# FFN bias moved into a per-batch row of the second product, its rounded part on GpSimd; positive parts of Q and K and the first layer norm's scaling on ScalarE

## The diff under test

With t the pre-activation without its bias and B the bias per feature, max(t + B, 0) = max(t, -B) + B. The kernel now forms max(t, -B), and the product of the missing B with W2 is taken from a row per batch, which takes the place of b2's row.

- GpSimd's add_bias (one chunk behind fraction) and ScalarE's act_high go; GpSimd forms the rounded max(t, -B) in one instruction, for chunk c-2, right after fraction of c. VectorE's act_low takes -B in place of 0.
- The row b2 - (-B) W2 of each batch is formed at the start by eight small products, goes through DRAM and is loaded once per batch. Its matmuls now follow the first product of each bank.
- positive_part (two VectorE instructions per 128 rows) becomes two ScalarE instructions behind the negative part.
- apply_a goes from VectorE to ScalarE as scale * x + bias; GpSimd forms the bias in two further small instructions of rstd_a. In a window it stands after sine of f = 1.

```diff
# GpSimd
 def rstd_a(H):
     stand_wait(gp, held, aggr_a, TPG * H + TPG)
+    stand_wait(gp, held, xn_a_s, TPG * H)
     gp.tensor_scalar(ve_a[:, :], mv_a[:, :, 1], 1.0, LN_EPS, ALU.mult, ALU.add).then_inc(ve_a_s, 1)
     ...
+    gp.tensor_scalar(nm_a[:, :], mv_a[:, :, 0], -1.0, None, ALU.mult).then_inc(nm_a_s, 1)
+    gp.tensor_tensor(nb_a[:, :], nm_a[:, :], rs_a[:, :], ALU.mult).then_inc(nb_a_s, 1)
-def add_bias(c, g, f):
+def act_high(c, g, f, few):
     stand_wait(gp, held, t_s, c + 1)
-    gp.tensor_scalar(wk[:, f % 4, :], wk[:, f % 4, :], 1.0, cur_f[:, g, FC + f:FC + f + 1],
-                     ALU.mult, ALU.add).then_inc(tb_s, 1)
+    if not few:
+        stand_wait(gp, held, f2_mm, c - 1)
+    gp.tensor_scalar(a_hi[:, f % 2, :], wk[:, f % 4, :], cur_f[:, g, FC + f:FC + f + 1], None,
+                     ALU.max).then_inc(ahi_s, 1)
 # in the window
     fraction(c, f)
+    if f > 1:
+        act_high(c - 2, g, f - 2, first and f < 4)
+    elif not first:
+        act_high(c - 2, 1 - g, FC - 2 + f, False)
     ...  rstd_b, add_exp_k
-    if f > 0:
-        add_bias(c - 1, g, f - 1)
-    elif not first:
-        add_bias(c - 1, 1 - g, FC - 1)
# ScalarE
+def apply_a(H, b, g):
+    act.wait_ge(nb_a_s, H + 1)
+    ...
+    for t in range(TPG):
+        act.activation(xn_a[:, t, :], xr[:, b % XR, g * TPG + t, :], ACT.Identity,
+                       scale=rs_a[:, t:t + 1], bias=nb_a[:, t:t + 1]).then_inc(xn_a_s, 1)
-def negative_part(H, t):
+def both_parts(H, t, b, g):
     ...
     act.activation(er[:, t, :], Q[t % 2][:, :], ACT.Relu, scale=-1.0).then_inc(relu_s, 1)
+    act.activation(q_ring[:, b % 2, g * TPG + t, :], Q[t % 2][:, 0:D], ACT.Relu).then_inc(qpos_s, 1)
+    ...
+    act.activation(kf[:, t, :], Q[t % 2][:, D:QK], ACT.Relu).then_inc(kpos_s, 1)
-def act_high(c, f, few):
-    act.wait_ge(tb_s, c + 1)
-    ...
-    act.activation(a_hi[:, f % 2, :], wk[:, f % 4, :], ACT.Relu).then_inc(ahi_s, 1)
 # in the window
     sine(c, f)
+    if f == 1 and do_a:
+        apply_a(H, bh, g)
# VectorE: apply_a and positive_part go
-def act_low(c, f):
+def act_low(c, g, f):
     dve.wait_ge(ahi_s, c + 1)
-    dve.scalar_tensor_tensor(out=a_lo[:, f % 2, :], in0=wk[:, f % 4, :], scalar=0.0,
-                             in1=a_hi[:, f % 2, :].bitcast(F32), op0=ALU.max,
+    dve.scalar_tensor_tensor(out=a_lo[:, f % 2, :], in0=wk[:, f % 4, :],
+                             scalar=cur_f[:, g, FC + f:FC + f + 1], in1=a_hi[:, f % 2, :].bitcast(F32), op0=ALU.max,
                              op1=ALU.subtract).then_inc(alo_s, 1)
# TensorE
-def ffn_down(c, G, f):
+def ffn_down(c, G, f, b=None):
     ...
     if f == 0:
         ...
-        for p in range(2):
-            pe.matmul(Y[p][:, :], ones2[:, :], b2_rows[:, :], start=True, stop=False)
+        pe.wait_ge(b2_rows_in, 16 * b + 16)
     for t in range(TPG):
         ...
+        if f == 0 and t % 2 == 1:
+            last = pe.matmul(Y[t // 2][:, :], ones2[:, :], b2_rows[:, b % 2, :], start=False, stop=False)
```

More of the change, by code:

```diff
@@ L56, in adaln_block @@
     out_v = out.rearrange("b (p t) d -> b p t d", p=P)
-    split_rows = nc.dram_tensor("split_rows", (BATCH, 2, QK + 2 * D), F32, kind="Internal").ap()
+    split_rows = nc.dram_tensor("split_rows", (BATCH, 2, QK + 4 * D), F32, kind="Internal").ap()
     full_rows = nc.dram_tensor("full_rows", (BATCH, 3, D), F32, kind="Internal").ap()
@@ L82, in adaln_block @@
         ones2 = sb("ones2", [2, P], F32R)
-        b2_rows = sb("b2_rows", [2, 2 * D], F32R)
+        b2_rows = sb("b2_rows", [2, 2, 2 * D], F32R)
         CW = 2 * FC + 2 * DC
@@ L99, in adaln_block @@
         rs_a = sb("rs_a", [P, TPG])
+        nm_a, nb_a = sb("nm_a", [P, TPG]), sb("nb_a", [P, TPG])
         xn_a = sb("xn_a", [P, TPG, D])
@@ L153, in adaln_block @@
         qk8 = nt[0:BATCH, 0, :]
-        b2f = qp[0:2, 0:2, :].rearrange("p t d -> p (t d)")
+        b2_8 = zv[0:BATCH, 3, :]
+        go2 = wk[0:BATCH, 3, 0:2 * D]
         c8, th_rows = nt[0:BATCH, 1, 0:D], nt[0:4 * FC, 1, D:D + P]
-        b2h = qk_rows[:, 1, :]
         stage_qkv = stage[:, 0:DC * QKV].rearrange("p (k n) -> p k n", k=DC)
@@ L174, in adaln_block @@
             sem(n) for n in ("turned", "ce_s", "silu_s", "mod_mm", "modT_s", "trig_s"))
-        bias_mm, b1_mm, rows_s, b2hi_s, b2_s = (sem(n) for n in ("bias_mm", "b1_mm", "rows_s", "b2hi_s", "b2_s"))
+        bias_mm, b1_mm, rows_s, b1_neg_s, bw_mm, b2_s = (
+            sem(n) for n in ("bias_mm", "b1_mm", "rows_s", "b1_neg_s", "bw_mm", "b2_s"))
         fixed_s, wqkv_hi_s, wqkv_lo_s, w1_hi_s, w1_lo_s, w2_hi_s, w2_lo_s = (
@@ L179, in adaln_block @@
         x_in, x_out0, x_out1 = sem("x_in"), sem("x_out0"), sem("x_out1")
[L180 to L184, removed]
+        qk_rows_in, o_rows_in, b2_rows_in, prep_rows_in, gb_in = (
+            sem(n) for n in ("qk_rows_in", "o_rows_in", "b2_rows_in", "prep_rows_in", "gb_in"))
+        cura_s, stat_a, aggr_a, ve_a_s, rs_a_s, nm_a_s, nb_a_s, xn_a_s = (
+            sem(n) for n in ("cura_s", "stat_a", "aggr_a", "ve_a_s", "rs_a_s", "nm_a_s", "nb_a_s", "xn_a_s"))
         tr_a, hT_hi_s, hT_lo_s = sem("tr_a"), sem("hT_hi_s"), sem("hT_lo_s")
@@ L196, in adaln_block @@
         tr_h, h2_hi_s, h2_lo_s = sem("tr_h"), sem("h2_hi_s"), sem("h2_lo_s")
-        curf_s, f1_mm, y_s, kr_s, fr_s, sn_s, t_s, tb_s, ahi_s, alo_s, f2_mm = (
-            sem(n) for n in ("curf_s", "f1_mm", "y_s", "kr_s", "fr_s", "sn_s", "t_s", "tb_s", "ahi_s", "alo_s", "f2_mm"))
+        curf_s, f1_mm, y_s, kr_s, fr_s, sn_s, t_s, ahi_s, alo_s, f2_mm = (
+            sem(n) for n in ("curf_s", "f1_mm", "y_s", "kr_s", "fr_s", "sn_s", "t_s", "ahi_s", "alo_s", "f2_mm"))
         z_s, y_out = sem("z_s"), sem("y_out")
@@ L273, in load_o_rows, with load_b2_rows @@
                 sp.dma_start(o_rows[:, :].bitcast(F32), split_rows[b, :, QK:QK + 2 * D]).then_inc(o_rows_in, 16)
+            def load_b2_rows(b):
+                sp.dma_start(b2_rows[:, b % 2, :].bitcast(F32),
+                             split_rows[b, :, QK + 2 * D:QK + 4 * D]).then_inc(b2_rows_in, 16)
             def load_prep_rows(b):
@@ L291, in _ @@
             sp.dma_start(full_rows.rearrange("b r d -> b (r d)"), full8).then_inc(rows_out, 16)
-            sp.wait_ge(b2_s, 2)
             sp.wait_ge(rows_out, 80)
@@ L306, in _ @@
             load_qk_rows(2)
+            sp.wait_ge(b2_s, 2)
+            sp.dma_start(split_rows[:, 0, QK + 2 * D:QK + 4 * D], sp_hi[:, 0:2 * D].bitcast(F32)).then_inc(rows_out, 16)
+            sp.dma_start(split_rows[:, 1, QK + 2 * D:QK + 4 * D], sp_lo[:, 0:2 * D].bitcast(F32)).then_inc(rows_out, 16)
+            sp.wait_ge(rows_out, 112)
+            load_b2_rows(0)
+            sp.wait_ge(b2_rows_in, 16)
+            load_b2_rows(1)
             sp.wait_ge(mg_s, 1)
@@ L327, in batch @@
                     load_gb(b + 1)
+                if left >= 2:
+                    sp.wait_ge(b2_rows_in, 16 * b + 32)
+                    load_b2_rows(b + 2)
                 sp.wait_ge(y_out, TPG * (G + 2))
@@ L370, in rstd_a @@
                 stand_wait(gp, held, aggr_a, TPG * H + TPG)
+                if not (isinstance(H, int) and H == 0):
+                    stand_wait(gp, held, xn_a_s, TPG * H)
                 gp.tensor_scalar(ve_a[:, :], mv_a[:, :, 1], 1.0, LN_EPS, ALU.mult, ALU.add).then_inc(ve_a_s, 1)
@@ L373, in rstd_a @@
                 gp.tensor_tensor(rs_a[:, :], ve_a[:, :], expo[:, :], ALU.pow).then_inc(rs_a_s, 1)
+                gp.tensor_scalar(nm_a[:, :], mv_a[:, :, 0], -1.0, None, ALU.mult).then_inc(nm_a_s, 1)
+                gp.wait_ge(nm_a_s, H + 1)
+                gp.wait_ge(rs_a_s, H + 1)
+                gp.tensor_tensor(nb_a[:, :], nm_a[:, :], rs_a[:, :], ALU.mult).then_inc(nb_a_s, 1)
             def rstd_b(J):
@@ L469, in window @@
                         add_exp_q(H - 1, b + LEAD - 1 if g == 0 else b + LEAD, 1 - g)
+            gp.wait_ge(rows_out, 112)
             windows(gp, window)
-            add_bias(GROUPS * FC - 1, 1, FC - 1)
+            act_high(GROUPS * FC - 2, 1, FC - 2, False)
+            act_high(GROUPS * FC - 1, 1, FC - 1, False)
             residual(GROUPS - 1, BATCH - 1, 1)
@@ L486, in _ @@
                               v.rearrange("(o n) -> o n", o=1).broadcast_to([BATCH, D])).then_inc(ld_rows, 16)
-            for i in range(2):
-                act.dma_start(b2f[:, i * D:(i + 1) * D],
-                              b2.rearrange("(o n) -> o n", o=1).broadcast_to([2, D])).then_inc(ld_b2, 16)
+            act.dma_start(b2_8, b2.rearrange("(o n) -> o n", o=1).broadcast_to([BATCH, D])).then_inc(ld_b2, 16)
             act.wait_ge(ld_qkv, 48)
             act.activation(wqkv_hi[:, :, :], stage_qkv, ACT.Copy).then_inc(wqkv_hi_s, 1)
+            def apply_a(H, b, g):
+                act.wait_ge(nb_a_s, H + 1)
+                if not (isinstance(H, int) and H == 0):
+                    act.wait_ge(tr_a, 2 * H)
+                for t in range(TPG):
```

(94 more changed lines are left out.)

## What the kernel has to compute

```python
h = layernorm(x) * (1 + ca) + sa
x = x + ga * (attention(h) @ Wo + bo)             # q, k = elu(.) + 1;  out = q (k^T v) / (q . sum k)
h = layernorm(x) * (1 + cb) + sb
hidden = h @ W1 + b1                              # 256 -> 1024
imag   = w_im * sin(theta + 0.1 * hidden)
phase  = cos(theta) * w_re + sin(theta) * w_im
a      = relu(hidden + 0.1 * phase * imag)
x = x + gb * (a @ W2 + b2)                        # 1024 -> 256
```

## The kernel as it stood

| | before |
|---|---|
| median of 3 runs (lowest to highest) | 860.88 us (847.86 to 861.38) |
| profiled execution, span | 858.4 us |
| TensorE matmul busy | 762.5 us (89%) |
| VectorE busy | 640.7 us (75%) |
| ScalarE busy | 422.1 us (49%) |
| GpSimd busy | 557.5 us (65%) |
| mean granted TensorE clock | 0.964 |

### One profiled run, no edit

How to read it: one execution, slowest core, us unless ns; L and a number is a source line. 1 busy time by engine, 2 the same in 40 slices (tenths; PEclk the granted TensorE clock), 3 DMA queues, 4 the chain that set the end, 5 groups by cost and what they waited for, 6 DMA issues and landing times. The chain is left out here.

```text
span 858.4 us, 13453 instructions
## 1 busy us (share of the span) xinstructions
PE 762.5 (89%) x4267; PEld 619.7 (72%) x4267; DVE 640.7 (75%) x1231; ACT 422.1 (49%) x682; POOL 557.5 (65%) x579
## 2 busy tenths in 40 slices
PE   6999698999798998989889997989989888888884
PEld 4767476877677876877768776877868777776764
DVE  4846775887969787697969788697868958676653
ACT  1434363656346464645536464454646553444442
POOL 2134365686667786576757776577856866778574
PEclk9989998999999998999999998999999999999999
DMA  4340000000200001000200002000000000000000
GB/s 174 120 150 13 0 1 1 13 26 1 81 7 32 1 15 64 12 25 0 80 0 12 25 0 80 12 25 0 31 0 12 24 1 32 2 24 7 25 26 24
DMA packets 9908, 25.26 MB, mean 29 GB/s; under 512 B 1026, under 2 KB 6222, under 8 KB 8852
## 3 DMA queue, kind: packets, MB, share of 16 engines
q1 hardware_dynamic: 9740, 24.81, 8.0%
q10 hardware_dynamic: 136, 0.05, 0.0%
HBM read 16.38 MB, written 8.48 MB: 29 GB/s over the span
## 5 line engine op out<-in xcount | busy, mean ns | idle before, releaser
L413 POOL TENSOR_TENSOR wk<-wk,nt 128x512 f32<-128x512 f32 x128 | 199.1, 1556 | 167.7 <-DVE nt L865 167.7
L559 ACT ACTIVATE wk<-wk 128x512 f32<-128x512 f32 x128 | 80.8, 631 | 161.7 <-POOL wk L413 161.6
L1025 PE MATMUL Y<-w_hi,a_hi 128*128 128x256 f32 x512 | 150.0, 293 | 6.7 <-DVE a_lo L877 6.7
L877 DVE SCALAR_TENSOR_TENSOR a_lo<-wk,a_hi 128x512 fp32r<-128x512 f32 x128 | 134.2, 1048 | 23.8 <-ACT a_hi L566 21.8
L871 DVE SCALAR_TENSOR_TENSOR wk<-wk,gcoef,U 128x512 f32<-128x512 f32 x128 | 94.2, 736 | 67.1 <-ACT wk L559 66.8
L1026 PE MATMUL Y<-w_lo,a_hi 128*128 128x256 f32 x512 | 143.1, 279 | 0.0
L1027 PE MATMUL Y<-w_hi,a_lo 128*128 128x256 f32 x512 | 142.8, 279 | 0.0
L1025 PE MATMUL U<-h_hi,w_hi 128*128 128x512 f32 x256 | 112.7, 440 | 12.2 <-DVE wk L871 10.1
L553 ACT ACTIVATE wk<-U,cur_f 128x512 f32<-128x512 f32 x128 | 86.9, 679 | 60.9 <-PE U L1027 60.9
L1025 PEld LDWEIGHTS Y<-w_hi,a_hi 128*128 128x128 f32 x512 | 96.9, 189 | 18.0 <-DVE a_lo L877 8.8
L865 DVE TENSOR_SCALAR nt<-wk 128x512 f32<-128x512 f32 x128 | 67.2, 525 | 51.7 <-ACT wk L553 51.6
(11 more groups left out here) (184 smaller groups left out, 1631.4 us busy)
## 6 DMA issues: line engine op xcount, KB each, us to landing
xr<-in_L_attn_x SPq DMA_DIRECT2D x8, 1024.0 KB, 5.2
out<-xr SPq DMA_DIRECT2D x16, 512.0 KB, 2.6
stage<-in_L_ffn_W SPq DMA_DIRECT2D x2, 1024.0 KB, 5.3
q_ring<-in_L_wmod SPq DMA_DIRECT2D x1, 1536.0 KB, 6.2
ga_b<-full_rows SPq DMA_DIRECT2D x8, 128.0 KB, 2.7
bv_b<-full_rows SPq DMA_DIRECT2D x8, 128.0 KB, 3.0
gb_b<-full_rows SPq DMA_DIRECT2D x8, 128.0 KB, 2.9
stage<-in_L_attn_Wq SPq DMA_DIRECT2D x1, 256.0 KB, 9.2
```

The source lines that it names most:

```text
L413: gp.tensor_tensor(wk[:, f % 4, :], wk[:, f % 4, :], nt[:, f % 2, :], ALU.subtract).then_inc(fr_s, 1)
L559: act.activation(wk[:, f % 4, :], wk[:, f % 4, :], ACT.Sin, scale=SIN_SCALE).then_inc(sn_s, 1)
L877: dve.scalar_tensor_tensor(out=a_lo[:, f % 2, :], in0=wk[:, f % 4, :], scalar=0.0, in1=a_hi[:, f % 2, :].bitcast(F32), op0=ALU.max, op1=AL ...
L1025: pe.matmul(out, a[0], b[0], start=first, stop=False)
```

## Forecast, written ahead of the run

TensorE is busiest, but VectorE's nearly unbroken list bounds f = 0 to 4. Stalls of 9.8 us less 2.7, 1.9 and about 2, plus 0.5 or so: 3.7 us a window, about 60 over 16 windows; 920 us, range 878 to 953.

## Timing with the edit

Change in run time: +24.2%.

The changed kernel takes 1062.12 us (median of 4 runs, 1054.75 to 1064.19) against 859.27 us for the kernel before in the same comparison: a ratio of 1.242, 95% interval 1.232 to 1.252. The forecast was 920 us.

What follows compares the result with a forecast made beforehand.

Steps and rivals of the forecast that it cites:

- Direction and mechanism: VectorE, every chunk: act_low of c-2 waits for GpSimd's step behind fraction of c; forecast slower, chance 0.83 for over 2%.
- The failed step: VectorE's stall per chunk for fraction and the new GpSimd step: 1.27 + 0.69 = about 2.0 us, 9.8 us for five chunks.
- The second term: GpSimd's other work before a fraction, and apply_a ahead of the next turns on ScalarE: may add 0.5 us or so.
- The credits: Set against 9.8 us of stalls in f = 0 to 4: 2.7 us apply_a, the old 1.9 us wait, about 2 us quieter access.
- quieter access: VectorE in f = 0 to 4: about 2 us gained, since an act_low took 1.67 us beside busy neighbours, 0.68 us alone.
- The start changes little: At the kernel's start, the change was said to alter little; no size given.
- The chunks f = 5 to 7 hide their stalls: In each window's f = 5 to 7 VectorE has idle time, so the new stalls there were said to be hidden.
- The other side: Freed VectorE runs ahead, most of TensorE's 26.3 us wait for the second norm's scaling goes: about 838 us; faster by over 2%: 0.09.

## Afterwards

### Why the forecast was right in its mechanism and wrong in its size

The kernel went from 859 to 1062 us because VectorE now stands still in 127 of the 128 chunks, 419 us in all, for a high part that GpSimd makes only after the fraction of a later chunk. With the FFN part of the change alone (the bias moved, the high part on GpSimd) the kernel took 1068.4 us; with the rest alone (positive parts and apply_a on ScalarE) 889.4 us. Two properties of the new GpSimd step make the loss, its place and its length, and with both undone the kernel took 868.5 us:

| new step on GpSimd | max, 1.56 us | multiply-add, 0.69 us |
|---|---|---|
| behind fraction | 1062.1 us (the change) | 967.0 us |
| ahead of fraction | 932.9 us | 868.5 us |

**Direction and mechanism: right.** The forecast said that the low part of chunk c-2 now waits for a step behind the fraction of chunk c, whose input VectorE itself has just made, so that VectorE idles in every chunk. That is the 418.7 us wait, 127 times, against 21.8 us before. Moving this one step ahead of fraction, with no instruction changed, gave back 129 us.

**The failed step: "1.27 + 0.69 = about 2.0 us, taking the new step to cost what add_bias did".** The old step was a multiply and add, the new one a max. Measured each on its own on GpSimd, the multiply-add took 0.69 us and the max 1.55 us, to an f32 or a rounded tile alike. So the bare stall is 2.9 us, fraction's 1.28 us included, not 2.0. With the multiply-add in the new step's place the kernel took 967.0 us: the mis-sized price is 95 of the 142 us by which the forecast missed. The Trainium skill (GPSIMD Engine Reference, Engine selection) says of add, multiply and max on GpSimd that one-input forms run roughly at line rate. Here two such forms of the same size differ by more than a factor of two, and the measurement decides.

**The second term too small: GpSimd's other work, put at 0.5 us a window or so.** At the forecast's own price (the multiply-add behind fraction), five chunks of a window stood still for 13.1 us (3.58, 3.33, 2.07, 2.06, 2.08), not 9.8, since GpSimd's scaling of q and rstd_a stand ahead of fraction in the first two. The stretch f = 0 to 4 took 37.4 us, 6.0 more than before, where the forecast had 3.7 for the whole window: 2.3 us too little, times 16 windows about 37 us. The fifteen windows behind the first bear that size out: they took 509.0 us there instead of 418.3, 6.0 a window.

**The credits: right in the window that the forecast read, one of them missing in the windows of another kind.** Against the stalls the forecast had set 2.7 us for apply_a and about 2 us for quieter access. In its window VectorE's busy time in f = 0 to 4 fell from 28.9 to 23.8 us, 2.5 more than apply_a's 2.7. In the windows that alternate with these it fell only from 24.4 to 21.6, though apply_a alone had taken 3.7 us there, so the credit for quieter access is missing in them. The reading behind it was off too: the act_low of 0.68 us that the forecast called alone was joined by a fraction 0.16 us after its start, and that fraction took 1.67 us instead of 1.27.

**"The start changes little": wrong by 13 us.** ScalarE's first phase step of the windows begins at 118.3 us, before at 105.1. With the FFN part alone it begins at 104.9, with the rest of the change alone at 113.2. So the later start comes with the positive parts and apply_a on ScalarE: 8 us by themselves, the other 5 only where both parts are in.

**"The chunks f = 5 to 7 hide their stalls": right in the windows that hold projections, wrong in the last four.** In the second to the twelfth window TensorE has next to no idle time in that stretch, before or after, and the eleven took 231.5 us instead of 222.3, at granted clocks of 0.82 to 1.00 (before, 0.85 to 1.00). In the last four no later group is left to project, TensorE idles, and they took 66.2 us instead of 48.2.

**The other side (VectorE gets ahead, 838 us): did not come,** though its first half did: TensorE's wait for the second norm's scaling fell from 26.3 to 11.8 us. The freed 130 us of VectorE turned into waiting. ScalarE's added work is not free either: with it alone, VectorE's waits for sine and phase grew from 118 to 182 us, and the kernel lost 28 us. That is no fixed price: with the same work on ScalarE, but the high part taken off it and made by the short step ahead of fraction, the kernel lost 10 us. Which piece of that part loses most was not tried.

### What to carry to other kernels

When a step moves to another in-order engine, look where it lands in that engine's list: behind an instruction that waits for the consumer's own last output, it makes a round trip that the consumer must sit through each time, and all of the target's other work ahead of it counts too. Price the step by a row of the same operation on the same engine, not by the row of the step it replaces; where there is none, measure the form by itself, which needs a few instructions at the end of a kernel.

### What the runs showed of the hardware

A max against a value per partition, 128x512 on GpSimd, took 1.55 us, a multiply and max 2.0 us, a multiply and add 0.69 us; the type of the output made no difference.

VectorE's act_low, with two inputs in SBUF, took 0.75 us while GpSimd was quiet and 1.75 us where add_exp_k began beside it (at 491.50 and 491.43 us in the kernel after). The Trainium skill (SBUF — State Buffer, Who interferes with whom) says that such a VectorE instruction contends with a GpSimd one that reads SBUF; the rows agree. In these traces the one that begins second pays. In the kernel before, act_low ran for 0.68 us from 426.13, and the fraction that began while it ran took 1.67 us instead of 1.27:

```profile
426.29 1.67 POOL L413 TENSOR_TENSOR wk<-wk,nt 128x512 f32<-128x512 f32 x1 [2.18 <-DVE nt L865]
```

In the kernel with the max ahead of fraction, all 74 act_lows that began while a two-input GpSimd instruction ran took 1.74 to 1.78 us, and all 52 that such an instruction joined took 0.73 to 0.75.

TensorE's granted clock fell after a pause. In the kernel after it stood still for 2.5 us in f = 2 of the window above, and soon after that the passes of the second product, first 0.12 us apart, came 0.21 us apart. The granted clock of the stretch up to the pause's end was 1.00, its upper level of 2.4 GHz, that of the later stretch 0.50, its lower level of 1.2 GHz (start and end, length in us, TensorE's busy us, granted clock; the last two columns are DMA):

```profile
499.82 0.36 PE L1025 MATMUL Y<-w_hi,a_hi 128*128 128x256 f32 x1 [2.54 <-issue]
...
500.25 0.28 PE L1025 MATMUL Y<-w_hi,a_hi 128*128 128x256 f32 x1
500.37 0.27 PE L1026 MATMUL Y<-w_lo,a_hi 128*128 128x256 f32 x1
...
502.02 0.41 PE L1025 MATMUL Y<-w_hi,a_hi 128*128 128x256 f32 x1
502.24 0.41 PE L1026 MATMUL Y<-w_lo,a_hi 128*128 128x256 f32 x1
```

```profile
494.00:499.80 5.80, 3.28 (x23) 1.00 0.00 0
502.00:504.30 2.30, 2.30 (x10) 0.50 0.23 90
```

Over the whole span the mean granted clock went from 0.964 to 0.907, and TensorE's busy time from 762.5 to 850.2 us for nearly the same matmuls. How much of the loss that is by itself was not separated from the waits. In f = 0 to 4 it shows no cost: with the multiply-add behind fraction, five windows with the same work (every second one from the third to the eleventh) took 37.4 to 37.5 us there at granted clocks from 0.86 to 0.98.
